# Merging pair probabilities into a fine tile: one instruction of 1600 columns for two of 800

## The diff under test

`merge` loses its argument for the half. It writes all 1600 columns of a tile with one instruction, which stands at the place where the first of the tile's two halves stood in VectorE's list; the other call is gone. The semaphore `merged` is one for a tile instead of one for each half, and `make_y` and `tile_half_maximum` wait for it. `merge` waits for both halves of the tile's exponentials.

```diff
-        merged = sem_grid("merged", TILES, 2)
+        merged = sems("merged", TILES)
...
             def make_y(b, c, t):
                 after(gT_scaled_ready[t], b + 1)
-                after(merged[t][c // 2], b + 1)
+                after(merged[t], b + 1)
...
                 if t % 2 == 0:
                     for child in (t, t + 1):
-                        after(merged[child][h], b - 1)
+                        after(merged[child], b - 1)
...
-            def merge(b, t, h):
+            def merge(b, t):
                 after(ratio_ready, 2 * (b + 1))
                 after(pair_merged[t // 2], b + 1)
+                for h in range(2):
+                    after(probs_ready[t][h], b + 1)
                 nc.vector.scalar_tensor_tensor(
-                    out=probs[0:WK, b % 2, t, half(h)], in0=pair_probs[0:WK, b % 2, t // 2, half(h)],
-                    scalar=ratio[0:WK, b % 2, t:t + 1], in1=probs[0:WK, b % 2, t, half(h)],
-                    op0=ALU.mult, op1=ALU.add).then_inc(merged[t][h], 1)
+                    out=probs[0:WK, b % 2, t, :], in0=pair_probs[0:WK, b % 2, t // 2, :],
+                    scalar=ratio[0:WK, b % 2, t:t + 1], in1=probs[0:WK, b % 2, t, :],
+                    op0=ALU.mult, op1=ALU.add).then_inc(merged[t], 1)
...
             invert_sums(5)
             tile_half_maximum(6, 2, 0)
             save_y(4, 0)
-            merge(5, 3, 1)
+            merge(5, 3)
             tile_half_maximum(6, 2, 1)
             save_y(4, 2)
             tile_maximum(6, 2)
-            merge(5, 0, 0)
+            merge(5, 0)
             y_maximum(4, 2)
             tile_half_maximum(6, 1, 0)
             pair_sum(6, 0, 0)
...
             invert_y_sum(4)
             pair_sum(6, 0, 1)
             tile_maximum(6, 1)
-            merge(5, 0, 1)
-            merge(5, 1, 1)
+            merge(5, 1)
             tile_half_maximum(6, 3, 0)
...
             quad_sum(6, 0)
             quad_sum(6, 1)
-            merge(5, 3, 0)
             coarse_maximum(6, 2)
-            merge(5, 2, 0)
+            merge(5, 2)
             residual(4, 0)
             coarse_maximum(6, 1)
             invert_quad_sums(6)
             residual(4, 3)
             coarse_maximum(6, 0)
             residual(4, 2)
-            merge(5, 1, 0)
-            merge(5, 2, 1)
...
             save_y(5, 2)
-            merge(6, 3, 0)
+            merge(6, 3)
             invert_sums(6)
             merge_into_pair(6, 0)
             tile_half_maximum(7, 0, 0)
-            merge(6, 1, 0)
+            merge(6, 1)
             tile_maximum(7, 0)
-            merge(6, 0, 0)
+            merge(6, 0)
             save_y(5, 3)
             save_y(5, 0)
             tile_half_maximum(7, 2, 1)
...
             sum_halves(7, 1, 1)
-            merge(6, 2, 0)
-            merge(6, 2, 1)
+            merge(6, 2)
             coarse_maximum(7, 2)
             residual(4, 1)
             invert_sums(7)
             residual(5, 0)
-            merge(6, 3, 1)
             invert_quad_sums(7)
-            merge(6, 0, 1)
             residual(5, 3)
             invert_pair_sums(7)
             pair_ratios(7)
             residual(5, 1)
-            merge(6, 1, 1)
             merge_into_pair(7, 1)
             ratios(7)
             save_y(6, 0)
-            merge(7, 3, 1)
-            merge(7, 3, 0)
-            merge(7, 2, 0)
+            merge(7, 3)
+            merge(7, 2)
             merge_into_pair(7, 0)
             save_y(6, 1)
-            merge(7, 0, 1)
-            merge(7, 1, 0)
+            merge(7, 0)
+            merge(7, 1)
             save_y(6, 3)
             save_y(6, 2)
-            merge(7, 2, 1)
             y_maximum(6, 2)
-            merge(7, 0, 0)
             residual(5, 2)
             invert_y_sum(6)
-            merge(7, 1, 1)
             save_y(7, 1)
```

More of the change, by code:

```diff
@@ L1495, in _ @@
             tile_half_maximum(1, 3, 1)
-            merge(0, 1, 1)
-            merge(0, 3, 1)
+            merge(0, 1)
+            merge(0, 3)
             pair_sum(1, 1, 0)
@@ L1500, in _ @@
             tile_half_maximum(1, 3, 0)
-            merge(0, 2, 1)
+            merge(0, 2)
             quad_sum(1, 0)
             tile_maximum(1, 3)
-            merge(0, 0, 1)
-            merge(0, 3, 0)
+            merge(0, 0)
             quad_sum(1, 1)
-            merge(0, 0, 0)
-            merge(0, 2, 0)
             sum_halves(1, 3, 0)
-            merge(0, 1, 0)
             coarse_maximum(1, 1)
@@ L1543, in _ @@
             tile_maximum(2, 3)
-            merge(1, 2, 0)
+            merge(1, 2)
             quad_sum(2, 0)
-            merge(1, 3, 1)
-            merge(1, 2, 1)
+            merge(1, 3)
             quad_sum(2, 1)
@@ L1553, in _ @@
             coarse_maximum(2, 2)
[L1554 to L1558, removed]
+            merge(1, 1)
+            merge(1, 0)
             tile_half_maximum(3, 0, 0)
@@ L1581, in _ @@
             tile_maximum(3, 1)
-            merge(2, 1, 1)
+            merge(2, 1)
             tile_half_maximum(3, 3, 0)
@@ L1588, in _ @@
             quad_sum(3, 0)
-            merge(2, 3, 1)
+            merge(2, 3)
             tile_maximum(3, 3)
@@ L1592, in _ @@
             residual(1, 3)
-            merge(2, 1, 0)
             quad_sum(3, 1)
@@ L1600, in _ @@
             coarse_maximum(3, 1)
-            merge(2, 0, 1)
-            merge(2, 0, 0)
+            merge(2, 0)
             sum_halves(3, 3, 1)
-            merge(2, 2, 1)
-            merge(2, 3, 0)
+            merge(2, 2)
             tile_half_maximum(4, 0, 1)
@@ L1609, in _ @@
             tile_half_maximum(4, 0, 0)
-            merge(2, 2, 0)
             pair_ratios(3)
@@ L1619, in _ @@
             tile_half_maximum(4, 2, 1)
-            merge(3, 2, 1)
+            merge(3, 2)
             save_y(2, 1)
@@ L1630, in _ @@
             invert_y_sum(2)
-            merge(3, 2, 0)
             tile_maximum(4, 1)
-            merge(3, 3, 0)
+            merge(3, 3)
             tile_half_maximum(4, 3, 0)
@@ L1642, in _ @@
             quad_sum(4, 1)
-            merge(3, 3, 1)
             residual(2, 2)
@@ L1647, in _ @@
             residual(2, 3)
-            merge(3, 1, 0)
-            merge(3, 1, 1)
-            merge(3, 0, 1)
+            merge(3, 1)
+            merge(3, 0)
             coarse_maximum(4, 1)
-            merge(3, 0, 0)
             sum_halves(4, 3, 1)
@@ L1666, in _ @@
             tile_half_maximum(5, 2, 0)
-            merge(4, 2, 1)
+            merge(4, 2)
             save_y(3, 3)
@@ L1679, in _ @@
             tile_half_maximum(5, 3, 0)
-            merge(4, 2, 0)
             quad_sum(5, 0)
@@ L1683, in _ @@
             tile_half_maximum(5, 3, 1)
-            merge(4, 1, 1)
+            merge(4, 1)
             tile_maximum(5, 3)
-            merge(4, 3, 0)
+            merge(4, 3)
             pair_sum(5, 1, 1)
-            merge(4, 0, 1)
+            merge(4, 0)
             residual(3, 3)
@@ L1693, in _ @@
             quad_sum(5, 1)
-            merge(4, 1, 0)
             coarse_maximum(5, 2)
@@ L1697, in _ @@
             residual(3, 0)
-            merge(4, 0, 0)
             tile_half_maximum(6, 0, 1)
@@ L1704, in _ @@
             sum_halves(5, 3, 1)
-            merge(4, 3, 1)
             merge_into_pair(5, 0)
```

## The computation

```python
def conv1x1(x, w, b):
    return jnp.einsum('bctv,oc->botv', x, w) + b[None, :, None, None]
...
# psp: means over T in windows, for 1, 4, 8 and 16 windows, joined
g_x = psp(conv1x1(x, g_w, g_b))
phi = g_x
g_perm = jnp.swapaxes(g_x, 1, 2)
theta = conv1x1(x, theta_w, theta_b).reshape(B, C2, T * V)
theta = jnp.swapaxes(theta, 1, 2)
f = jnp.einsum('bnc,bcs->bns', theta, phi)
f = jax.nn.softmax(f, axis=-2)
y = jnp.einsum('bns,bsc->bnc', f, g_perm)
y = jax.nn.softmax(y, axis=-2)
y = jnp.swapaxes(y, 1, 2).reshape(B, C2, T, V)
y = conv1x1(y, W_w, W_b)
z = y + x
inv = jax.lax.rsqrt(bn_var + eps)
z = (z - bn_mean[...]) * (inv * bn_gamma)[...] + bn_beta[...]
return jax.nn.relu(z)
```

## The kernel as it stood

| | before |
|---|---|
| time, median of 3 runs | 300.9 us (300.81 to 313.95) |
| the profiled execution, span of the slowest core | 298.8 us (all cores 292.6 to 298.8) |
| TensorE matmuls busy | 276.8 us, 93% |
| VectorE busy | 266.0 us, 89%, 507 instructions |
| ScalarE busy | 201.7 us, 68% |
| GpSimd busy | 99.7 us, 33% |
| merges of 800 columns (L1387), 64 | 68.0 us, mean 1087 ns |
| merges into pairs, 1600 columns (L1379), 16 | 33.1 us, mean 2083 ns |

### Its profile

One profiled execution on the slowest core, in us unless ns is written; L12 is line 12 of the kernel. 1 busy time (PEld: TensorE's weight loads), 2 busy tenths in 40 slices (PEclk: granted clock), 3 DMA queues, 4 the chain that ended last, 5 costly groups with the idle time before them and its releaser, 6 DMA issues. The chain is left out here.

```text
span 298.8 us, 3395 instructions; the slowest of 8 cores (292.6 to 298.8 us)
## 1 busy us (share of the span) xinstructions
PE 276.8 (93%) x1016; PEld 185.2 (62%) x1016; DVE 266.0 (89%) x507; ACT 201.7 (68%) x330; POOL 99.7 (33%) x99
## 2 busy tenths in 40 slices
PE   7979797989989989999899979999999897999993
PEld 7757485747755667567555658666765575555551
DVE  0556859998999999999999998999999999999952
ACT  1338779569659647995498926896589438970674
POOL 1039991605033262332653171364524300000000
PEclk9999979999999999999999997999999999999998
DMA  5599000000005600055002730026300000151255
GB/s 151 163 281 319 18 2 0 2 1 0 0 2 202 234 4 1 0 192 217 32 0 82 251 110 0 1 112 219 111 0 0 2 0 0 55 213 66 110 219 219
DMA packets 10354, 26.83 MB, mean 90 GB/s; under 512 B 1504, under 2 KB 2144, under 8 KB 10336
## 3 DMA queue, kind: packets, MB, share of 16 engines
q1 hardware_dynamic: 9216, 26.22, 25.1%
q10 hardware_dynamic: 1120, 0.40, 0.6%
HBM read 13.51 MB, written 13.11 MB: 89 GB/s over the span
## 5 line engine op out<-in xcount | busy, mean ns | idle before, releaser
L520 PE MATMUL banks<-probs,gT_scaled 100*128 100x400 f32 (+1 forms) x256 | 91.5, 501 | 1.1 <-DVE probs L1387 1.0
L1015 ACT ACTIVATE probs<-banks,neg_max 125x800 f32<-125x800 f32 x64 | 58.8, 922 | 36.1 <-DVE neg_max L1312 34.0
L520 PEld LDWEIGHTS banks<-probs,gT_scaled 100*128 100x128 f32 (+1 forms) x256 | 47.8, 189 | 35.9 <-issue 4.0
L1387 DVE SCALAR_TENSOR_TENSOR probs<-pair_probs,ratio,probs 100x800 f32<-100x800 f32 x64 | 68.0, 1087 | 0.0
L512 PE MATMUL banks<-theta_hi,phi_hi 128*125 128x400 f32 x128 | 54.1, 422 | 8.7 <-DVE y_sb L1396 3.8
L535 PE MATMUL banks<-y_sb,Ww_scaled 128*128 128x400 f32 x128 | 46.3, 503 | 2.0 <-ACT theta L1002 1.0
L475 PE MATMUL banks<-x_ring,tw_sb 128*128 128x400 f32 x128 | 45.8, 502 | 1.6 <-ACT probs L1015 1.0
L513 PE MATMUL banks<-theta_lo,phi_hi 128*125 128x400 f32 x128 | 44.7, 349 | 0.0
L514 PE MATMUL banks<-theta_hi,phi_lo 128*125 128x400 f32 x128 | 44.7, 349 | 0.0
L382 POOL TENSOR_TENSOR theta_lo<-theta,theta_hi 128x800 fp32r<-128x800 f32 x14 | 28.9, 2066 | 47.2 <-ACT theta_hi L1007 47.1
L343 POOL TENSOR_TENSOR pair_sums<-x_ring 128x800 f32<-128x800 f32 x14 | 26.1, 1872 | 38.2 <-DMA x_ring<-in_x 38.2
(11 more groups left out here) (69 smaller groups left out, 301.7 us busy)
## 6 DMA issues: line engine op xcount, KB each, us to landing
x_ring<-in_x SPq DMA_DIRECT2D x32, 400.0 KB, 4.8
out<-x_ring SPq DMA_DIRECT2D x32, 400.0 KB, 2.5
tw_sb<-in_theta_wT ACTq DMA_DIRECT2D x1, 128.0 KB, 6.3
gw_sb<-in_g_wT ACTq DMA_DIRECT2D x1, 128.0 KB, 7.8
Ww_sb<-in_W_wT ACTq DMA_DIRECT2D x1, 128.0 KB, 8.2
tb_sb<-in_theta_b ACTq DMA_DIRECT2D x1, 0.5 KB, 8.8
gb_sb<-in_g_b ACTq DMA_DIRECT2D x1, 0.5 KB, 9.2
bn<-in_bn_params ACTq DMA_DIRECT2D x1, 5.0 KB, 7.8
```

The lines of the kernel that those rows point to most:

```text
L520: nc.tensor.matmul(banks[:, Y_AT[b][c], 0:CW], gT_scaled[0:rows(t), b % 2, t * P:(t + 1) * P], probs[0:rows(t), b % 2, t, chunk(c)], start ...
L1015: nc.scalar.activation(pairs_of(probs[0:WL, b % 2, t, half(h)]), score_ps(b, t, h)[0:WL], ACT.Exp, bias=neg_max[0:WL, b % 2, t:t + 1], acc ...
L1387: nc.vector.scalar_tensor_tensor(out=probs[0:WK, b % 2, t, half(h)], in0=pair_probs[0:WK, b % 2, t // 2, half(h)], scalar=ratio[0:WK, b % ...
```

## Measured

New time over old: 1.064, so slower.

The changed kernel takes 320.0 us in the median against 300.9 us, a ratio of 1.064 with a 95% interval of 1.057 to 1.070: it is slower by 19 us. The forecast was 303.0 us in a range of 298.5 to 309.0. Some executions of either kernel (313.95 us before, 326.4 us changed) have one die at a lower granted clock and take longer; the ratios leave them out, the medians do not.

The account below looks back on a forecast made before the run. VectorE and TensorE were taken to share the limit through the steady part. The sum was 300.9 - 0.5 (shift against saving) + 2.5 (TensorE's waits), about 303 us; predicted 303.0 us, range 298.5 to 309.0.

Parts of the forecast that it names:

- The saving, 0.13 us a pair and 4.0 us in all: VectorE's merges: one 1600-column instruction takes 1.80 us against 1.93 for two halves; 32 pairs give 4.0 us of VectorE time.
- 2.5 us of it, from batches 0 to 4: Twenty pairs of merges in batches 0 to 4 save at most 2.5 us, set against the 2.0 us delay later.
- The stretch of batch 5 and of most of batch 6's merges: VectorE, 210.92 to near 251 us: seven full merges, 12.6 us, replace eleven half merges, 10.6 us; last maxima 2.0 us later.
- Two to three us for TensorE's waits over eight batches: TensorE gets the first half 0.84 us later at each merge; estimated 2 to 3 us of waits, with almost no slack.
- The rival, that VectorE alone sets the pace: VectorE alone limits the kernel throughout, so all 4.0 us saved come back, for 297 us; no separate chance given.

## Review

### Why the prediction was wrong

The main cause is that the second half of each merge was moved ahead of work for which the other engines wait. With the 64 half merges and their semaphores left as they were, and only their order changed to that of the diff, the kernel took 330.3 us (its profiled execution 325.4), 1.096 times the time before (1.076 to 1.117); the change itself took 320.0 us, 1.064 times. With merges joined only at six places where both halves already stood together, the ratio was 1.000 (0.998 to 1.003).

- **The saving, 0.13 us a pair and 4.0 us in all: the size was right, its use was not.** Two whole merges took 3.59 us together, 1.80 each, and the merges' busy time fell from 68.0 to 63.3 us. The Trainium skill, in "VectorE: DVE Perf Modes", section on the TRN2 errata, says that the latency exposed between instructions is paid once by one large tile and each time by many small ones; that joining saves 0.13 us a pair agrees. But the prediction set 2.5 us of it, from batches 0 to 4, against later losses. In the changed kernel nothing of it came back: by the end of batch 3's y VectorE already ran 13.0 us later than in the kernel before. The 0.8 us saved by the six joined pairs did not show either.
- **The stretch of batch 5 and of most of batch 6's merges (210.92 to 251 us in the kernel before), forecast as 2.0 us later: missed.** By the starts of the same instructions, median of eight cores, VectorE's delay grew there from 14.7 to 19.0 us, by 4.3 us instead of 2.0. Batch 6 cost what was forecast, 0.84 us at each of three merges, 2.5 us together. Batch 5 was to win 0.5 us and lost 1.4: two half merges that left the end of its list (1.9 us) had stood just ahead of an instruction that needs ScalarE's exponentials, and VectorE now idles there for 1.86 us. The timeline of the changed kernel:

```profile
244.01 0.98 DVE L1415 TENSOR_TENSOR x_ring<-banks,x_ring 128x800 f32<-128x800 f32 x1
246.85 0.23 DVE L1373 TENSOR_SCALAR pair_ratio<-coarse_zsum,coarse_zinv 100x2 f32<-100x2 f32 x1 [1.86 <-ACT pair_probs L1025]
```

  Taken from a place where the engine would otherwise wait, they saved next to nothing there, and cost their full length where they were put.
- **Two to three us for TensorE's waits over eight batches: the step that failed most.** The prediction saw TensorE get each first half 0.84 us later, merge by merge, and did not add these up. But y of two chunks needs the merges of all four tiles, so the moved halves add up ahead of it: 4 times 0.84, 3.4 us. In batch 0 the time from the start of the first merge to the end of the fourth one needed was 7.5 us before (56.14 to 63.7 us) and 10.9 us after (53.13 to 64.0 us). Before, the other four halves were made while TensorE multiplied the first ones; after, TensorE waits 2.93 us and VectorE then waits 2.14 and 4.31 us. Batches 0 and 1 together lost 11.0 us, of which the lower clock (next item) is some 3.4. With the change in these two batches alone the kernel took 309.4 us (1.036), and with it in the other six alone 308.1 us (1.030).
- **The clock: left out of the sum.** The rows that the prediction read show a granted clock of 1.00, and it has no term for a fall. Behind the wait of 2.93 us, and again behind three waits of 1.12, 1.49 and 1.56 us, TensorE was granted 0.51, that is 1.2 GHz, for a stretch of 7 us each on core 3. With the waits of batches 0 and 1 filled by 28 small matmuls the clock stayed at 1.00 there, VectorE's last residual came 15.9 us later than in the kernel before and not 19.4, and the kernel took 316.4 us, not 320.0 (the intervals of the two overlap). So by the traces about 3.5 us of the loss are the clock's; the other 16 are there with the clock up in these stretches.
- **The rival, that VectorE alone sets the pace and 4.0 us come back, for 297 us:** it did not happen. In the stretches in which VectorE had been busy for 29.30 and 30.00 of 30 us (190 to 250 us) it is busy for 27.62 and 28.04.

Moving the one merge that TensorE was seen to wait for (tile 2 of batch 0) up by three instructions took its wait from 2.93 to 0.58 us and gave no time, 320.2 us: the wait moved to the next merge, 3.24 us. So the single wait in the trace looks like a symptom of the sum ahead of the fourth tile.

Still open is how the 8 us of batches 2 to 7 divide. By the starts of the same instructions they fall at merges that grew ahead of maxima and residuals, at VectorE instructions that took longer than their kind (last section), and at waits such as the one of 1.86 us; no run told these apart.

### What to carry to other kernels

Where two engines run interleaved lists, joining two instructions saves one start and end (0.13 us here) but moves half of the work (0.83 us here). Join them only where they already touch; otherwise price everything between them as delayed, add up all the moved pieces ahead of the consumer that needs them together, and ask what was hidden behind the piece that is taken away. Where TensorE is nearly full, a wait longer by 2 us can also cost it its clock (2.93 us for 0.98 here). A trial that changes only the order, and nothing else, tells what the order costs from what the joining costs in one run.

### What the runs showed of the hardware that was not expected

The lower clock came behind quite short waits: behind three of 1.12, 1.49 and 1.56 us with matmuls between them, and in the kernel before, on its slowest core alone, at 180.6 us behind a single one of 1.91 us (a granted clock of 0.94 over 160 to 190 us). Twelve matmuls of 112 columns kept the clock up where TensorE otherwise waited 2.93 us. They accumulate into unused columns of the bank of the y chunk in progress. In the timeline of the filled kernel on core 3 they are 24 records, and 0.27 us of the wait are left:

```profile
58.70 2.83 PE L469 MATMUL banks<-ident 128*128 128x112 f32 x24
61.79 2.25 PE L525 MATMUL banks<-probs,gT_scaled 100*128 100x400 f32 x6 [0.27 <-DVE probs L1398]
```

Some VectorE instructions take much longer than others of their form: whole merges have a median of 1876 ns and a longest of 3590 ns, half merges before 1043 and 2377 ns. Over all eight cores 67 instructions before and 82 in the changed kernel took over 0.4 us longer than the median of their kind, and GpSimd was at work during every one of them. They are merges of both kinds, quad sums and the small ratios and sums; no maximum, residual or saved y chunk is among them. An example from the changed kernel, where other quad sums take 0.98 us:

```profile
96.86 2.26 POOL L382 TENSOR_TENSOR theta_lo<-theta,theta_hi 128x800 fp32r<-128x800 f32 x1 [4.63 <-ACT theta_hi L1007]
97.31 2.66 DVE L1327 CUSTOM_DVE_ANT_0 quad_probs<-pair_probs 100x800 f32<-100x800 f32 x1
```

The quad sum began 0.45 us after GpSimd's instruction and ended 0.85 us after it. The added time comes to 9.2 us a core before and 11.7 us in the changed kernel, so it takes back 2.5 of the 4.0 us that joining saves VectorE. It comes to 13.9 us with the halves moved and not joined, which may be part of why that kernel is slower still. No run moved GpSimd's work, so that GpSimd holds VectorE up is read from the traces and not tested.
